# Loading the stacked query and key rows of an attention batch with 12 DMAs instead of 24, half of them from ScalarE's queue

**Profile.** The page is one execution under the profiler, slowest core; times in us unless marked ns, Lnnn a source line. Parts: engine busy times, 40 slices in busy tenths (PEclk is TensorE's granted clock), DMA queues, the critical chain, the costliest instruction groups (busy, mean ns, idle before and its releaser), DMA issues.

```text
span 747.5 us, 13050 instructions
## 1 busy us (share of the span) xinstructions
PE 542.2 (73%) x3770; PEld 313.3 (42%) x3787; DVE 427.1 (57%) x1149; ACT 300.8 (40%) x489; POOL 309.3 (41%) x352
## 2 busy tenths in 40 slices
PE   1766255756586459988989888987826599869993
PEld 1433254423343223444434444436724366546662
DVE  6676788899575377666757777723672122212221
ACT  1655025732154240445545554581312144424441
POOL 1343503543177360334334343452057677732222
PEclk9898577988789765699989999996655799979998
DMA  7000600000024440021221222003012222121110
GB/s 199 0 0 1 268 1 0 1 1 0 0 93 123 136 141 16 20 65 53 60 64 49 65 61 62 26 14 158 0 33 63 82 75 83 59 61 52 53 43 6
DMA packets 57000, 42.81 MB, mean 57 GB/s; under 512 B 7919, under 2 KB 54386, under 8 KB 56192
## 3 DMA queue, kind: packets, MB, share of 16 engines
q1 hardware_dynamic: 51104, 34.40, 15.3%
q0 software_dynamic: 3264, 6.32, 2.4%
q10 hardware_dynamic: 2592, 1.61, 0.8%
HBM read 24.44 MB, written 17.99 MB: 57 GB/s over the span
## 4 chain that ended last, share of the span: by engine, by line
PE 30%; issue 19%; SPq 19%; POOL 12%; DVE 11%; ACT 4%; DMA 2%; DVEq 1%; POOLq 0%; ACTq 0%
SPq L399 15%; PE ps L1354 9%; PE ps L1370 4%; PE ps L1208 4%; SPq L426 3%; PE ps L1142 3%; POOL sorted_in L565 2%; POOL sorted_res L565 2%; PE ps L1260 2%; POOL XR L524 2%; ACT stack_k L765 2%; PE ps L1228 2%; DVE mix L927 2%; PE ps L1129 2%; DVE xs L853 2%
## 5 line engine op out<-in xcount | busy, mean ns | idle before, releaser
L995 DVE TENSOR_REDUCE M<-ps 128x2 f32<-128x512 f32 (+1 forms) x192 | 126.3, 685 | 56.5 <-PE ps L1208 54.7
L735 ACT ACTIVATE Pt<-ps 128x1024 f32<-128x1024 f32 x96 | 98.0, 1024 | 113.6 <-PE ps L1216 113.6
L549 POOL TENSOR_SCALAR_AFFINE_SELECT Pt<-Pt 128x512 f32<-128x512 f32 (+1 forms) x96 | 75.5, 787 | 143.9 <-ACT Pt L735 143.9
L1208 PE MATMUL ps<-stack_k,stack_q 48*128 48x256 bf16 (+1 forms) x512 | 83.5, 270 | 17.0 <-DMA stack_q<-hp 14.7
L1098 DVE TENSOR_TENSOR gv<-tr,ps 128x512 f32<-128x512 f32 x38 | 26.2, 688 | 115.8 <-ACT tr L771 115.8
L1354 PE MATMUL ps<-stack_q,stack_k 128*128 x152 | 80.6, 655 | 10.1 <-ACT stack_k L765 10.0
L1216 PE MATMUL ps<-stack_q,stack_k 50*128 50x128 bf16 (+1 forms) x512 | 74.2, 256 | 0.0
L1129 PE MATMUL ps<-ident,xs 128*128 128x128 f32 x128 | 24.6, 325 | 61.9 <-DVE xs L853 57.3
L1260 PE MATMUL ps<-Pt,Vx 128*32 128x128 f32 (+1 forms) x1024 | 64.5, 348 | 4.2 <-ACT xs L726 3.2
L594 POOL DMA_INDIRECT out<-stack_k x38 | 37.5, 987 | 67.3 <-DVE stack_k L1107 61.9
L1177 PE MATMUL ps<-ga,W_qk 128*128 128x512 f32 x64 | 41.9, 815 | 31.2 <-DVE mix L964 27.2
(11 more groups left out here) (152 smaller groups left out, 1053.7 us busy)
## 6 DMA issues: line engine op xcount, KB each, us to landing
qk_parts<-Y SPq DMA_DIRECT2D x16, 384.0 KB, 2.9
stack_q<-qk_parts SPq DMA_DIRECT2D x192, 32.0 KB
stack_k<-qk_parts SPq DMA_DIRECT2D x192, 32.0 KB
sorted_res<-stack_q SPq DMA_DIRECT2D x2, 1225.5 KB, 9.2
stack_k<-sorted_res SPq DMA_DIRECT2D x38, 64.5 KB, 1.9
sorted_in<-stack_q SPq DMA_DIRECT2D x2, 1216.0 KB, 6.8
stack_k<-sorted_in SPq DMA_DIRECT2D x38, 64.0 KB, 2.0
X<-in_x SPq DMA_DIRECT2D x8, 256.0 KB, 6.0
```

Source lines behind the costliest of these rows:

```text
L549: pool.affine_select(part, part, pattern=[[0, 2 * nh], [1, P]], compare_op=ALU.is_ge, fill=zero, base=0, channel_multiplier=-1).then_inc(s ...
L735: nc.scalar.activation(Pt[:, (NG * u + g) % PTS, :].rearrange("p (k n) -> p k n", k=2), ps[:, 2 + 2 * (g % 2):4 + 2 * (g % 2), :], ACT.Exp ...
L995: dve.tensor_reduce(to, src, AX_X, ALU.max).then_inc(s_max.sem, 1)
L1208: return pe.matmul(bank[:, k * w:(k + 1) * w], QS[rows, lane, pair, q], KS[rows, lane, pair, 0:w], start=False, stop=True, skip_group_chec ...
```

**Timings so far.**

| what | value |
|---|---|
| time, median of 3 runs | 746.97 us (742.35 to 750.32) |
| profiled execution, its own time | 749.26 us |
| its span | 747.5 us |
| TensorE matmul busy | 542.2 us (73%) |
| VectorE busy | 427.1 us (57%) |
| ScalarE busy | 300.8 us (40%) |
| GpSimd busy | 309.3 us (41%) |
| share of the chain that ended last: sync queue, stack loads (L399) | 15% |
| the same: sync queue, rows of maxima (L426) | 3% |
| issue of one load of the key stack, least / median / longest | 277 / 278 / 1207 ns |

**Computes.**

```python
qkv = h @ attn_w
q, k, v = jnp.split(qkv, 3, axis=-1)
q = q.reshape(B, T, n_head, D)
...
q = q * cos + _rotate_half(q) * sin
k = k * cos + _rotate_half(k) * sin
scores = jnp.einsum('bqhd,bkhd->bhqk', q, k) / jnp.sqrt(jnp.float32(D))
scores = jnp.where(causal, scores, jnp.float32(-1e+30))
p = jax.nn.softmax(scores, axis=-1)
y = jnp.einsum('bhqk,bkhd->bqhd', p, v).reshape(B, T, C)
```

**Modification.** The DRAM tensor of parts is laid out by batch, and the columns of the query and key weights (and the rows of the rotation table) are permuted on the host, so that for one channel of the head size the 8 heads x 256 tokens of a batch are one run of 4 KB. A stack is filled with six loads (copies of 3, 2 and 1 parts for either half, of 24, 16 and 8 partitions), for the keys by reading one part several times, instead of twelve loads of 8 partitions in runs of 512 bytes. The stores of a chunk become four instead of two. The key loads of batches 4 to 15 are issued by ScalarE behind the last exponential of the batch four before; the query loads stay with the sync engine. Both engines' loops over the batches are unrolled.

```diff
...
                  w_router, w_up, w_down, ident_in, rope_in, mask_in, pick_in, before_in, block_in, code_in, out):
     x_tiles = x_in.rearrange("(n p) c -> p n c", p=P)
 
-    qk_dram = nc.dram_tensor("qk_parts", [2, 3, P, TOK], BF16, kind="Internal").ap()
+    qk_dram = nc.dram_tensor("qk_parts", [2, B, 3, P, T], BF16, kind="Internal").ap()
 
 
     sorted_in, sorted_res = ([nc.dram_tensor(f"{name}{g}", [GB * P, w], F32, kind="Internal").ap()
...
         s_rem, s_lo = signal("s_rem", 2), signal("s_lo", 2)
         s_tap = signal("s_tap")
         s_v = signal("s_v")
-        s_st = Lanes([sem(f"s_st{u}") for u in range(2)], 32)
-        s_ldst = Lanes([sem(f"s_ldst{u}") for u in range(LANES)], 16 * 24)
+        s_st = Lanes([sem(f"s_st{u}") for u in range(2)], 64)
+        s_ldst = Lanes([sem(f"s_ldst{u}") for u in range(LANES)], 16 * 12)
         s_mrow = Lanes([sem(f"s_mrow{u}") for u in range(LANES)], 64)
         s_S = signal("s_S", NS)
         s_max = signal("s_max", NS)
...
         ONE_HOT = [6 + g * (17 + E) for g in range(GROUPS_G)]
         ROUTED = [17 + g * (17 + E) for g in range(GROUPS_G)]
 
+        def stacked_rows(eng, stack, n, pieces, b, u):
+
+            for r in range(2):
+                for k, count, first in pieces:
+                    rows = slice(HALF * r + D * k, HALF * r + D * (k + count))
+                    if first is None:
+                        parts = qk_dram[n, b, 0:count, HALF * r:HALF * (r + 1), :].rearrange(
+                            "a (d h) t -> a d (h t)", h=HP)
+                    else:
+                        parts = qk_dram[n, b:b + 1, first, HALF * r:HALF * (r + 1), :].rearrange(
+                            "o (d h) t -> o d (h t)", h=HP).to_broadcast([count, D, HP * T])
+                    eng.dma_start(stack[rows, u, :, :], parts).then_inc(s_ldst.sems[u], 16)
+
+        def query_rows(eng, b, u):
+            stacked_rows(eng, QS, 0, ((0, 3, 0), (3, 2, 1), (5, 1, 2)), b, u)
+
+        def key_rows(eng, b, u):
+            stacked_rows(eng, KS, 1, ((0, 3, None), (3, 2, None), (5, 1, None)), b, u)
+
         block = ctx.enter_context(nc.Block())
 
 
...
 
                 for n in range(2):
                     sp.wait_ge(s_lo.sem, s_lo.done(c, n + 1))
-                    sp.dma_start(qk_dram[n, :, :, ds(c * CH, CH)].rearrange("a p t -> p a t"),
-                                 kq[:, u, n, :, :]).then_inc(s_st.sems[u], 16)
+                    for k in range(SPC):
+                        sp.dma_start(qk_dram[n, c * SPC + k, :, :, :].rearrange("a p t -> p a t"),
+                                     kq[:, u, n, :, k * T:(k + 1) * T]).then_inc(s_st.sems[u], 16)
 
 
             sp.wait_ge(prep_pool, 3)
...
                 for to, w in ((sorted_in, C), (sorted_res, C + 1)):
                     sp.dma_start(to[g].rearrange("(p n) c -> p (n c)", p=P), stack_q[:, 0:GB * w]).then_inc(zeroed, 16)
 
-            def load_stack(b, u, turn):
-
-                if not isinstance(b, int) or b >= LANES:
+            def load_queries(b, u, turn):
+
+                if b >= LANES:
                     sp.wait_ge(s_ST.sem, s_ST.done(b - LANES))
-                for n, (dst, split) in enumerate(((QS, Q_PART), (KS, K_PART))):
-                    for k, part in enumerate(split):
-                        for r in range(2):
-                            sp.dma_start(
-                                dst[HALF * r + D * k:HALF * r + D * (k + 1), u, :, :],
-                                qk_dram[n, part, HALF * r:HALF * (r + 1), ds(b * T, T)]
-                                .rearrange("(h d) t -> d h t", d=D),
-                            ).then_inc(s_ldst.sems[u], 16)
+                query_rows(sp, b, u)
 
             def first_stacks(c, u, turn):
 
...
                     sp.wait_ge(zeroed, 32 * GROUPS_G)
                 s_st.wait_done(sp, u, turn)
                 for b in range(c * SPC, (c + 1) * SPC):
-                    load_stack(b, b % LANES, b // LANES)
+                    load_queries(b, b % LANES, b // LANES)
+                    key_rows(sp, b, b % LANES)
 
             def other_stacks(b, u, turn):
-                if not isinstance(b, int) or b >= LANES:
-                    load_stack(b, u, turn)
+                if b >= LANES:
+                    load_queries(b, u, turn)
 
             def max_rows(b, u, turn):
 
...
 
             for u in range(2):
                 s_st.wait_done(sp, u, NCH // 2 - 1)
-            in_turn(sp, B, [(0, other_stacks), (2, max_rows)], LANES)
+            for s in range(B + 2):
+                if s < B:
+                    other_stacks(s, s % LANES, s // LANES)
+                if s >= 2:
+                    max_rows(s - 2, (s - 2) % LANES, (s - 2) // LANES)
 
 
             sp.wait_ge(s_ST.sem, s_ST.done(B - 1))
...
                         take_outputs(b - 1, 1)
                     if g == 4:
                         take_outputs(b, 0)
-                if isinstance(b, int) and b == B - 1:
+                if b == B - 1:
                     take_outputs(b, 1)
-
-            run_steps(act, B, attend, 2, peel=2)
+                if b + LANES < B:
+                    key_rows(act, b + LANES, (b + LANES) % LANES)
+
+            run_steps(act, B, attend, 2, loop=False)
             out_f = lambda c: s_out.freed(NEW0["F"] + c)
 
             def scale_g(c, u, turn):
...
+    by_dim = np.arange(C).reshape(2, HP, D).transpose(0, 2, 1).reshape(-1)
...
-    rope = np.stack([np.tile(np.cos(angle), (H, 1)), np.tile(np.sin(angle) * sign, (H, 1))], 1).astype(np.float32)
+    rope = np.stack([np.tile(np.cos(angle), (H, 1)), np.tile(np.sin(angle) * sign, (H, 1))], 1).astype(np.float32)[by_dim]
...
-        "w_qk": np.concatenate([wq, wq[:, turned], wk, wk[:, turned]], 1), "w_v": wv, "w_proj": g[F + "proj_w"],
+        "w_qk": np.concatenate([w[:, order[by_dim]] for w in (wq, wk) for order in (np.arange(C), turned)], 1), "w_v": wv, "w_proj": g[F + "proj_w"],
```

**Outcome.** The edit cost 1.2% of the run time.

The changed kernel took 752.89 us (median of 19 runs) against 744.82 us for the kernel before, measured anew beside it (19 runs): a ratio of 1.0121 with a 95% interval of 1.0092 to 1.0149. It lost about 9 us by the ratio (8.1 by the medians) where 15 were forecast to be gained. The medians are over all runs, while the ratios leave out disturbed runs, those over 1.5% above the fastest of their kernel (two of the changed kernel's 19).

A forecast was written before the change was run, and what follows sets the result against it. The sync engine's DMA queue was taken to pace the attention steps. 747 - 14.7 (TensorE's waits) - 3 (queue stalls) + 1 (ScalarE's loads) = 730 us, put at 732 for other waits that may show; range 724 to 743.

The forecast's parts named there:

- 15 were forecast to be gained: Whole kernel: from 747 us to a likeliest 732 us; faster by over 1% was given a chance of 0.76.
- That the sync engine's queue set the step, and would be relieved: Attention steps: the sync engine's DMA queue issues 12.4 us per batch of a 13.5 us step; the change leaves 5.1 us.
- the 14.7 + 3 us of the sum: Attention: TensorE's 14.7 us of waits for rows of maxima vanish, plus an estimated 3 us for stalls of the same queue.
- Bytes per batch are the same, and each load has a step to land: Attention loads: claimed unchanged bytes per batch and a step's time for each load to land; no cost in the sum.
- The doubled stores come before the attention steps: nothing: Stores ahead of the attention steps: doubling them was claimed to cost nothing.
- The issue at 0.40 us a load: Load issue: 4.83 / 12 = 0.40 us each, so six query loads and four rows take 5.1 us per batch.
- ScalarE's loads between two exponentials, allowed 1 us in all: ScalarE, attention: six key loads, about 2.4 us, slip the next exponential about 1.2 us, absorbed by idle time; 1 us allowed.
- The strongest way to the other side: ScalarE's queue: an issue costs 1.2 us instead of 0.40, +53 us, about 782 us; slower by over 1% given 0.08.

**Why the prediction was wrong.**

The main cause: a merged load is narrow, which means that few of the 16 DMA engines work it off, so each batch's 768 KB queue up on them, and what is issued behind them comes late: the rows of maxima in the attention, the stores in stage D. In the changed kernel the share of busy DMA engines is 0.26 early in a step's loads and 0.13, as much as two engines of sixteen, at its end, 12 us after the first issue, when the next loads come; the last row of maxima of a batch, 4 KB, took 5.2 to 8.4 us to land behind these loads, where it took 1.76 us before. The trace's semaphore increments, 64 for the loads of a batch, fit 3, 2 and 8 engines for the merged loads, where each load ran on 8 before; and two of the eight engines that carry a row delivered some 5 us after the others. With the same key loads laid out so that three parts form one dimension of 24 rows (wide keys) the kernel took 723.97 us; with only the queries loaded one part at a time and everything else as changed (wide queries), 729.24 us; with both, 719.19 us; the changed kernel took 752.89 us, the one before 744.82 us.

- **That the sync engine's queue set the step, and would be relieved: right.** The stack loads' share of the chain that ended last fell from 15% to 4%. With wide loads the step fell from 13.52 to 12.07 us, 11 x 1.45 = 16 us over eleven steps, near the 14.7 + 3 us of the sum. Some 2.6 us of that is TensorE itself, busy 131.1 us over the eleven steps before and 128.5 with even key loads, at a mean granted clock of 0.95 and 1.00. The gain exists; the change as made didn't reach it, and its step was 13.23 us.

- **"Bytes per batch are the same, and each load has a step to land", so the rows of maxima land before the next step: the step that failed in the attention.** It counted bytes, not the engines that carry them. With both stacks loaded wide, they were through in 8 us (share up to 0.67); on few engines they filled the whole step of 12 us and more. In a step followed through (loads issued from 411.74 us on) the loads landed 0.9 us after TensorE was ready for them, and the rows of maxima, issued in time behind them (the last at 418.54 us), only at 426.74 us, 1.6 us after it was ready. TensorE still waited 9.7 us for them at the heads of steps, against 14.7 us before and none in the kernels with wider loads.

- **"The doubled stores come before the attention steps: nothing": the step that failed in stage D, and the larger loss.** Stage D issues the loads of four batches between its stores, on one queue; the stores then wait behind the backlog. One store took 3.09 us to issue and one 7.9 us to land, against at most 1.08 and 4.4 us before, and ScalarE, which needs the buffer back, waited 28.7 us instead of 18.3. From the first store to the first row of maxima the kernel took 89.3 us instead of 79.7. Not the doubling did it: with doubled stores kept, the wait fell to 20.2 us with wide queries, 15.4 with wide keys and 10.5 with both, where the stretch was 282.39 - 210.38 = 72.0 us.

- **The issue at 0.40 us a load: too low, without consequence on the sync engine.** A merged load took 0.63 us (median), six took 3.8 to 4.4 us instead of 2.4. The queue of the sync engine had room for that.

- **ScalarE's loads between two exponentials, allowed 1 us in all: about right, though by another sum.** Six took 3.92 us instead of 2.4, so in some steps two exponentials ran back to back behind them. With wide queries and these loads unchanged that happened too, and the step was 12.15 us against 12.07 with cheaper key loads, under 1 us over eleven steps. While loads are narrow, a few us of ScalarE's queue stay open: with these loads moved to the sync engine the kernel took 750.57 us, ratio 1.0035 (0.9982 to 1.0088) against 1.0121 (1.0092 to 1.0149), from runs that spread over 15 us.

- **The strongest way to the other side was the wrong one.** It made each issue on ScalarE cost 1.2 us; the median was 0.63. Loads on few engines, the actual way, weren't considered, though the patterns in the diff show 3, 2 or 1 parts as the outermost dimension. By the rule of the Trainium skill ("DMA: Bandwidth & Descriptors", section "Why a DMA increments its semaphore by 16 and not by 1") that gives 3, 2 and 8 engines, and 12, 16 and 8 for the evenly strided key loads. The trace agrees, in the share of 0.13 to 0.26 and in the 64, 108, 140 and 184 increments per batch that these counts give for the changed kernel and for the kernels with wide keys, wide queries and both; it doesn't name single engines, so that they are the lowest-numbered rests on the page.

The sum in the profiled executions: +9.7 us in stage D, -2.0 us in the attention, which is 7.7 us; the medians differ by 8.1 us. The two profiled executions themselves differ by only 2.7 us, for the stretches ahead of the first store and behind the last row, where the change does nothing, were 3.1 and 1.9 us shorter in the kernel after.

**What to carry to other kernels.**

Count a transfer's time on its busiest DMA engine, not its bytes over sixteen: by the rule above, which the counted increments bear out, look at the outermost dimension of both sides, and when merging small loads, lay the source out so that the merged rows form one evenly strided dimension. Read it off the DMA share in windows of 2 us: a low, flat share (0.13 here) while someone waits for a transfer points to a load on few engines, not to an idle queue. Look also at small transfers issued behind such loads: here a row of 4 KB landed up to 8.4 us after its issue, and TensorE waited for it. And check what else uses the queue in stages ahead of the one that is tuned; here stores whose buffers were waited for cost 9.7 us where the attention won 2.

**What the runs showed that was not expected.**

- A load of 24 or 16 rows of 4 KB took 0.31 us to issue (median over the key loads on the sync engine's queue) where its source rows form one dimension, and 0.63 us where the part is a dimension of its own. One part of 8 rows took 0.30 us (median over the query loads) in the kernels that load queries one by one, but 0.43 us among the merged loads of the changed kernel. So twelve small loads were issued in 4.0 us, about the time of six merged ones (3.8 us).
- A backlog holds up the queue that issues: the first stores behind the loads took up to 3.09 us each to issue in the changed kernel and at most 1.08 us before; with both stacks loaded wide it was at most 1.60 us.
